# CIN tower, blocks 12 to 15: two more products per block on GpSimd, two fewer on VectorE, and another order of the pairs

## The diff under test

For the blocks 12 to 15, GpSimd makes NAT pairs 0, 1 and 2 of layer 1 (before: 0 and 1) and NAT pairs 2 and 3 of layer 2 (before: 3). VectorE makes the other eleven instead of thirteen (and layer 0's two, as before). TensorE's order of the pairs in these blocks also changes: in layer 1 the first SWP pair comes before NAT 1, and in layer 2 the first SWP pair comes third instead of fourth, NAT 2 fourth instead of third, and NAT 3 seventh instead of fifth.

```diff
+    LAST_GATHERS = BLOCKS - 4
 
     def pool_l1(b):
-        return (3,) if b == 0 else (0, 1)
+        return (3,) if b == 0 else (0, 1) if b < LAST_GATHERS else (0, 1, 2)
 
     def pool_l2(b):
-        return (3,)
+        return (3,) if b < LAST_GATHERS else (2, 3)
...
     def l1_order(b):
         if b == 0:
             return [(NAT, 0), (NAT, 1), (NAT, 2), (SWP, 0), (SWP, 1), (SWP, 2), (NAT, 3), (SWP, 3)]
-        return [(NAT, 0), (NAT, 1), (SWP, 0), (SWP, 1), (SWP, 2), (SWP, 3), (NAT, 2), (NAT, 3)]
+        if b < LAST_GATHERS:
+            return [(NAT, 0), (NAT, 1), (SWP, 0), (SWP, 1), (SWP, 2), (SWP, 3), (NAT, 2), (NAT, 3)]
+        return [(NAT, 0), (SWP, 0), (NAT, 1), (SWP, 1), (SWP, 2), (SWP, 3), (NAT, 2), (NAT, 3)]
 
     def l2_order(b):
-        return [(NAT, 0), (NAT, 1), (NAT, 2), (SWP, 0), (NAT, 3), (SWP, 1), (SWP, 2), (SWP, 3)]
+        if b < LAST_GATHERS:
+            return [(NAT, 0), (NAT, 1), (NAT, 2), (SWP, 0), (NAT, 3), (SWP, 1), (SWP, 2), (SWP, 3)]
+        return [(NAT, 0), (NAT, 1), (SWP, 0), (NAT, 2), (SWP, 1), (SWP, 2), (NAT, 3), (SWP, 3)]
```

## What the kernel has to compute

```python
e = jnp.stack([tbl_0[ids[:, 0]], ..., tbl_31[ids[:, 31]]], axis=1)     # (1024, 32, 16)

def _L0_rec_ref(embeddings, W0, W1, W2):       # W0 (32, 32, 64), W1 and W2 (32, 64, 64)
    x0 = embeddings
    xk = x0
    outs = []
    for W in (W0, W1, W2):
        xk = jax.nn.relu(jnp.einsum('bmd,bhd,mhk->bkd', x0, xk, W))
        outs.append(jnp.sum(xk, axis=2))
    return jnp.concatenate(outs, axis=1)

z = _L0_rec_ref(e, L0_rec_W0, L0_rec_W1, L0_rec_W2)
h = jnp.concatenate([z, dense_ctx], axis=1)
h = jnp.maximum(h @ W_top1 + b_top1, 0.0)
h = jnp.maximum(h @ W_top2 + b_top2, 0.0)
y = h @ W_top3
```

## Where the time went without the edit

| what | value |
|---|---|
| time, median of 3 | 694.28 us (693.61 to 695.04) |
| profiled execution, its own time | 694.99 us |
| span in the profile | 693.2 us |
| TensorE matmul busy | 600.1 us (87%) |
| VectorE busy | 549.7 us (79%) |
| ScalarE busy | 352.9 us (51%) |
| GpSimd busy | 467.3 us (67%) |
| us 600 to 640: TensorE, VectorE, ScalarE, GpSimd busy | 39.53, 39.28, 25.73, 18.51 us |
| granted TensorE clock, us 600 to 640 | 1.00 |

### One profiled run, no edit

One profiled execution on the slowest core, in us unless ns is written; L12 is line 12 of the kernel. 1 busy time (PEld: TensorE's weight loads), 2 busy tenths in 40 slices (PEclk: granted clock), 3 DMA queues, 4 the chain that ended last, 5 costly groups with the idle time before them and its releaser, 6 DMA issues. The chain is left out here.

```text
span 693.2 us, 8919 instructions
## 1 busy us (share of the span) xinstructions
PE 600.1 (87%) x3096; PEld 237.3 (34%) x3096; DVE 549.7 (79%) x273; ACT 352.9 (51%) x660; POOL 467.3 (67%) x325
## 2 busy tenths in 40 slices
PE   0017968499999999999999999999999999999987
PEld 0002222132443334343434343434333343434334
DVE  1002869269998999989898989898989899899872
ACT  0100474037383839293847556564837392929251
POOL 6777647879797878778787878786969070625120
PEclk9999988699999999999999999999999999999999
DMA  9549945955969596968889687959794959592000
GB/s 206 133 96 266 216 163 141 227 148 152 206 208 211 180 210 202 211 198 189 225 184 250 144 219 185 263 129 188 220 225 166 217 178 220 178 196 48 0 1 1
DMA packets 59320, 121.35 MB, mean 175 GB/s; under 512 B 15592, under 2 KB 32240, under 8 KB 59200
## 3 DMA queue, kind: packets, MB, share of 16 engines
q1 hardware_dynamic: 40336, 112.41, 64.6%
q10 hardware_dynamic: 10768, 6.53, 3.6%
q0 software_dynamic: 8192, 2.11, 3.2%
HBM read 116.82 MB, written 5.25 MB: 176 GB/s over the span
## 5 line engine op out<-in xcount | busy, mean ns | idle before, releaser
L403 DVE TENSOR_TENSOR z_dve<-xq,x0b 128x2048 f32<-128x2048 f32 x209 | 464.2, 2281 | 64.8 <-ACT xq L484 31.8
L704 PE MATMUL acc<-z_dve,w_cin 128*64 128x512 f32 x1672 | 381.4, 601 | 10.2 <-DVE z_dve L403 10.1
L344 POOL DMA_INDIRECT emb<-in_tbl_dram,ids_all x256 | 245.7, 960 | 74.1 <-issue 68.5
L360 POOL TENSOR_TENSOR z_pool<-x0b,xs 128x2048 f32<-128x2048 f32 x47 | 213.5, 4557 | 118.5 <-ACT xs L484 117.1
L704 PEld LDWEIGHTS acc<-z_dve,w_cin 128*64 128x64 f32 x1672 | 123.1, 138 | 235.8 <-issue 190.2
L484 ACT ACTIVATE xq<-acc 64x512 f32<-64x512 f32 x128 | 73.0, 570 | 170.2 <-PE acc L704 83.8
L492 ACT ACTIVATE xq<-acc 32x512 f32<-32x512 f32 x256 | 144.4, 564 | 3.8 <-DVE z_dve L403 0.4
L704 PE MATMUL acc<-z_pool,w_cin 128*64 128x512 f32 x376 | 91.4, 620 | 10.0 <-POOL z_pool L360 10.0
L484 ACT ACTIVATE xs<-acc 64x512 f32<-64x512 f32 x128 | 75.8, 592 | 2.7
L403 DVE TENSOR_TENSOR z_dve<-xq,x_rot 128x2048 f32<-128x2048 f32 x30 | 67.2, 2278 | 6.9 <-issue 6.5
L704 PE MATMUL acc<-z_dve,w_sym 128*64 128x512 f32 x256 | 59.9, 608 | 10.7 <-DVE z_dve L403 10.6
(11 more groups left out here) (41 smaller groups left out, 167.9 us busy)
## 6 DMA issues: line engine op xcount, KB each, us to landing
x0b<-x0t SPq DMA_DIRECT2D x120, 512.0 KB, 10.7
x_rot<-x0t SPq DMA_DIRECT2D x64, 512.0 KB
x_rep<-x0t SPq DMA_DIRECT2D x16, 512.0 KB, 3.9
emb<-in_tbl_dram,ids_all POOLq DMA_INDIRECT x256, 7.0
x0b<-x0t SPq DMA_DIRECT2D x16, 256.0 KB, 4.6
x0t<-emb_t ACTq DMA_DIRECT2D x28, 128.0 KB
w_cin<-in_L_rec_W_dram SPq DMA_DIRECT2D x16, 64.0 KB, 4.5
x_lo<-x0t SPq DMA_DIRECT2D x16, 64.0 KB
```

The costliest lines, as they stand in the source:

```text
L344: nc.gpsimd.indirect_dma_start(out=emb[:, D * f:D * f + D], out_offset=None, in_=tables[f], in_offset=bass.IndirectOffsetOnAxis(ap=ids_all ...
L360: nc.gpsimd.tensor_tensor(z_pool[:, n % ZP_SLOTS, :, :], x0b[b % 2][:, 2 * j:2 * j + 2, :], xs[:, :].unsqueeze(1).broadcast_to([P, 2, N]), ...
L403: nc.vector.tensor_tensor(z_dve[:, base % Z_SLOTS, :, :], in0.unsqueeze(1).broadcast_to([P, 2, N]), in1, ALU.mult).then_inc(z_made, 1)
L704: ins = nc.tensor.matmul(acc[l][K * side:K * side + K, :], weights[c], z[:, c, NH * side:NH * side + NH], start=start and c == 0, stop=sto ...
```

## A guess before measuring

The prediction took a latency chain after layer 1 (ScalarE's copies, then VectorE's first SWP product) to end TensorE's only real wait; 4 x 1.72 = 6.9 us, nothing added for GpSimd or VectorE, gave 701.2 us, range 698.0 to 704.0.

## On the chip

Change in run time: +1.1%.

The changed kernel takes 702.13 us (median of 10, 699.56 to 705.53) and the kernel before 694.12 us (median of 10, 692.89 to 695.41). The ratio is 1.0114, 95% interval 1.0094 to 1.0134: slower by 6.5 to 9.3 us.

What follows compares the result with a forecast made beforehand.

Steps and rivals of the forecast that it cites:

- forecast of a slower kernel: Whole kernel: 701.2 us, slower with chance 0.86, within 0.2% 0.07, faster 0.07.
- Layer 2 ends one pair later: Layer 2, four blocks: six pairs instead of five remain from the first SWP pair on, ending 1.72 us later each.
- VectorE's saving lies off the path: VectorE, per block: the 4.4 us saved lies off the path.
- The size of the wait: TensorE ahead of layer 2's first SWP pair: the wait grows from about 0.9 to about 2.6 us.
- GpSimd's added products cost nothing: GpSimd: added products of 4.5 us each let next NAT 0 be ready near 644.5, before TensorE; nothing added.
- The rival that VectorE's queue was the true limit: Layer 2, four blocks: first SWP product comes earlier, the 0.9 us gap goes, about 690.7 us; faster given 0.07.

## Looking back

### Why the forecast of a slower kernel held, and what it left out

**The cause.** The kernel got slower by its new order in layer 2 (702.13 us against 694.12; the forecast was 701.2), not by the new split of the products. The first SWP pair waits for a chain that starts when layer 1 ends: three copies on ScalarE (2.31, 2.40 and 4.59 us) and one product on VectorE. It takes 11.8 us before and after. TensorE used to do three NAT pairs in that time and now does two, so one pair of 1.72 us moved from inside the wait to behind it, in each of four blocks. With only the old layer 2 order put back the kernel took 697.55 us where the kernel before took 695.58 us and the changed one 706.22 us; with only the new order of layer 2 put into the kernel before, for TensorE and VectorE, it took 708.39 us. Layer 1's new order has no part in it: the first layer 1 that has it ended 36.74 us behind the one before it, as in the kernel before.

**Layer 2 ends one pair later: right, to 0.1 us in the trace.** The forecast was 4 x 1.72 = 6.9 us. With the wait filled by one pair's worth of matmuls with zero weights, the trace from the end of layer 1 of block 12 to the end of the kernel was 6.88 us longer than before, and that kernel took 701.07 us, 5.5 us above the kernel before on its chip (3.8 to 7.3 by the interval).

**VectorE's saving lies off the path: right.** Its 17.3 us less bought no time at the end. What it did do was swallowed. In block 14 of the kernel before, the weight loads waited 1.05 us for a VectorE product of layer 0, and layer 2 began 6.27 us after the end of layer 1. In the changed kernel that wait is gone and layer 2 begins after 5.63 us, but the chain to the SWP product is no shorter, so the wait for it is longer by just that.

**The size of the wait: too small, without harm to the sum.** The forecast took block 14's 0.87 us for all four blocks and made 2.6 us of it. The kernel before waited 1.53, 1.13, 0.87 and 0.83 us in blocks 12 to 15, and the changed one 3.25 us in block 12 and 2.85 us in block 13, one pair of 1.72 us more each time, and 3.24 us in block 14, for the reason just given. What was added up was the pair and not the wait, so the 6.9 us stand.

**GpSimd's added products cost nothing: right in the changed order only.** There, NAT 3 stands seventh, and with the wait filled those 6.88 us are the four pairs, which leaves nothing for GpSimd. With the old order of layer 2, NAT 3 stands fifth and the kernel is 2.83 us longer than before in the trace: TensorE waits for that product in every block, and after an odd block for a small ScalarE copy that comes late because ScalarE waited 4.61 us for GpSimd. The forecast judged only one wait, that for the next block's first pair.

**The step that failed: the sum had no term for TensorE's clock.** The forecast priced the longer wait as idle time only. In both traces of the changed kernel the clock then went to 1.2 GHz shortly after the wait in blocks 13 and 14, for about 3.4 us, which costs about 1.7 us each time; in block 15 it falls before and after the change, but before, the slow matmuls ran ahead of the SWP pair, where TensorE would have waited anyway (after them it still waited 0.83 us), while now the whole 1.7 us shows. In the rows, the number behind the records is the granted clock: 1.00 is 2.4 GHz, 0.50 is 1.2 GHz. The kernel before, PE alone in windows of one microsecond, ahead of its SWP pair:

```profile
664.00:665.00 1.00, 0.04 (x2) 0.93 0.00 0
665.00:666.00 1.00, 1.00 (x4) 0.50 0.00 0
666.00:667.00 1.00, 1.00 (x6) 0.50 0.00 0
667.00:668.00 1.00, 1.00 (x4) 0.50 0.00 0
```

Changed kernel, after its SWP pair began at 683.32:

```profile
684.00:685.00 1.00, 1.00 (x6) 0.78 0.00 0
685.00:686.00 1.00, 1.00 (x4) 0.50 0.00 0
686.00:687.00 1.00, 1.00 (x4) 0.50 0.00 0
687.00:688.00 1.00, 1.00 (x4) 0.51 0.00 0
```

From the end of layer 1 of block 12 to its end, the changed kernel was 11.94 us longer than before, with the wait filled 6.88 us: the difference, 5.06 us, is three such costs. With the wait filled, blocks 13 and 14 kept 1.00, block 15's fall came ahead of the fill and cost nothing, and the kernel was 5.15 us faster than the changed one on the same chip. That the array has these two levels and goes to the lower one when it has been idle is what the Trainium skill says in "TensorE: Matmul & The Clock Gate", Part 1, "What's actually happening". The traces agree on the levels, with 1.00 and 0.50 in the windows and a mixture only where a window holds the step. Each fall in blocks 12 to 15 stood behind an idle time of 1.97 us or more, but not each such idle time brought a fall (last section).

The measured loss of 8.0 us on the first chip is thus 6.9 us of order and, as the difference, 1.1 us that I put down to the clock: less than one such fall per execution, where the profiled one had three that cost time. On the second chip the same kernel lost 10.6 us (7.7 to 12.0 by the interval), where the upper end of the range, 704.0 us, allowed 9.7 over the 694.3 us of the kernel before. There 10.6 less 6.9 leaves 3.7 us, about two falls, and the direct comparison with the filled wait gives 5.15 us, three; the noise does not decide between them. So the order's 6.9 us were reasoned, but that the time on the first chip came out within 1 us of 701.2 was also luck: what the sum had left out came to only 1.1 us there. The executions without a trace fit this only loosely (their mean granted clock is 0.976 to 0.985 on the first chip, 0.971 in the profiled one); how often the clock falls in them was not measured block by block.

**The rival that VectorE's queue was the true limit fell.** By it, fewer products on VectorE would have brought the first SWP product earlier and given 690.7 us. VectorE was busy 39.28 of 40 us there (us 600 to 640), and yet with 2.24 us taken off it twice per block and the old order kept in layer 2, the kernel was still 2 us slower than before (0.8 to 3.1 by the interval), not faster. The Trainium skill, "Perfetto Trace Analysis", section "Optimization Strategies", advises to work on the engines that block the critical path when the matmul engine is idle; here the rows name VectorE as what released TensorE, but the time in front of it was ScalarE's copies, 9.3 of the 11.8 us.

### What to carry to other kernels

When products of one accumulation become ready by different chains, give TensorE those first that need the shortest chain, and count how many pairs fit into the latency of the longest one: here, moving its pair one place forward cost a whole pair (1.72 us) in each block, and no engine's busy share told it. A busy share near 98% on VectorE does not show that it is the limit; compare the start of the awaited product with the end of the copy that it reads (0.10 us here). A wait of some 2 us on TensorE has to be priced twice, as idle time and as the chance of a stretch at half clock behind it (five of nine such waits here, up to 1.7 us each), and filling it with matmuls that add nothing can be faster than leaving it empty (701.07 against 706.22 us here).

### What the hardware showed that I had not expected

TensorE idled for 1.97 to 2.38 us (matmul rows) ahead of the first SWP pair in blocks 12, 13 and 14 of the three traces that have the longer wait: two of the changed kernel, and one of the kernel before with only the new order of layer 2. In five of these nine cases the clock fell to 1.2 GHz, between 0.1 and 1.2 us after the restart of the matmuls: in block 13 each time, in block 14 twice of three (both traces of the changed kernel), in block 12 never. The same length of wait thus does or does not bring a fall, and what decides it is left open here. In the changed kernel a fall cost the full 1.7 us; in the kernel with only the new order, where TensorE went at VectorE's pace behind the wait, block 13, with its fall, grew over the kernel before by only 0.6 us more than block 14, which had none (3.77 against 3.17 us). The changed kernel, block 12, whose first SWP pair began at 566.70 after 2.36 us of idling:

```profile
566.00:567.00 1.00, 0.30 (x2) 1.00 1.00 344
567.00:568.00 1.00, 1.00 (x6) 1.00 1.15 377
568.00:569.00 1.00, 1.00 (x8) 1.00 0.82 145
```

Block 15 shows the same with a longer wait. Behind the 2.9 us ahead of layer 2's first pair the clock fell in the kernel before, in the changed kernel with the old order of layer 2, in the one with the filled wait and in the kernel before with only the new order; it held in both traces of the changed kernel. But behind the second wait of 2.91 us there, ahead of the first SWP pair, it fell in both. With the fill in place the idle time was 0.27 to 0.66 us in blocks 12 to 14, and the clock stayed at 2.4 GHz in all three.
